# VectorE sums more pairs of the last two segments, takes three more first passes, and two copying transfers go

### Which function is being tuned?

```python
Wh = item_embs @ W
We = entity_embs @ W
scores = (Wh @ a1)[:, None] + (We @ a2)[None, :]
e = jnp.where(scores > 0, scores, ALPHA * scores)
e = jnp.where(adj > 0, e, NEG_BIG)
attention = jax.nn.softmax(e, axis=1)
h_prime = attention @ entity_embs + item_embs
x = _layernorm(x + jax.nn.elu(h_prime), axis=-1)
```

### What does the change do?

`on_act` gives VectorE 16 first passes of the last segment's 23 tiles with a share of 0.3, and 13 with 0.42. The fifth segment's pairs 5 and 6 (tiles 37 to 40) are summed by VectorE; its pair 1, which two transfers copied, is added up by TensorE. In the last segment VectorE sums pairs 5, 6, 8 and 9 (tiles 52 to 55 and 58 to 61) where it summed 5 and 9. The joins start at tile 48 and not 55, and the sum of the fifth segment is taken up at tile 55 and not 49.

```diff
-ON_ACT = [0.57, 0.92, 0.9, 0.7, 0.68, 0.42]
+ON_ACT = [0.57, 0.92, 0.9, 0.7, 0.68, 0.3]
...
-JOIN_AT = 13
+JOIN_AT = 6
...
-ADDED_PAIRS = [[], [], [], [], [1], [0, 1, 2, 3, 4, 7]]
-ACCUMULATORS = [0, 0, 0, 0, 2, 3]
+ADDED_PAIRS = [[], [], [], [], [], [0, 1, 2, 3, 4, 7]]
+ACCUMULATORS = [0, 0, 0, 0, 0, 3]
 LATE_PAIRS = [0, 0, 0, 0, 0, 4]
-SUMMED_PAIRS = [[], [], [], [], [], [5, 9]]
+SUMMED_PAIRS = [[], [], [], [], [5, 6], [5, 6, 8, 9]]
...
-SUMS_UP_AT = 7
+SUMS_UP_AT = 13
...
             def add_up_sums(segments):
 
-                for q, s in enumerate(SUM_SEG):
-                    if s not in segments or q in MERGE[1:]:
-                        continue
+                taken = [(q, s) for q, s in enumerate(SUM_SEG) if s in segments and q not in MERGE[1:]]
+                for n, (q, s) in enumerate(taken):
...
                     for half in range(HALVES):
-                        at = (q % 2 * HALVES + half) * P // 4
+                        at = (n % 2 * HALVES + half) * P // 4
```

### What did one profiled run look like?

The page is one execution under the profiler, slowest core; times in us unless marked ns, Lnnn a source line. Parts: engine busy times, 40 slices in busy tenths (PEclk is TensorE's granted clock), DMA queues, the critical chain, the costliest instruction groups (busy, mean ns, idle before and its releaser), DMA issues.

```text
span 187.3 us, 3439 instructions; the slowest of 8 cores (184.9 to 187.3 us)
## 1 busy us (share of the span) xinstructions
PE 145.8 (78%) x1053; PEld 42.2 (23%) x1053; DVE 136.7 (73%) x266; ACT 133.6 (71%) x138; POOL 38.4 (21%) x62
## 2 busy tenths in 40 slices
PE   1404352699879977997998989989999999999800
PEld 0103201212312232222321222232223222223300
DVE  3398666675598979996899698942526449899493
ACT  3001562686899779997889979899998998883240
POOL 7996000200000000000000020000188952600000
PEclk9999999999999999999999999999999999999985
DMA  3999999999999999999999997001079999940001
GB/s 39 222 185 167 191 264 179 171 174 172 172 171 182 178 184 156 172 176 169 174 171 180 151 147 255 10 5 10 0 297 197 193 198 203 185 82 3 0 2 56
DMA packets 7020, 27.37 MB, mean 146 GB/s; under 512 B 1026, under 2 KB 1114, under 8 KB 5978
## 3 DMA queue, kind: packets, MB, share of 16 engines
q0 software_dynamic: 6048, 24.38, 72.2%
q1 hardware_dynamic: 810, 2.76, 5.7%
q10 hardware_dynamic: 144, 0.00, 0.0%
HBM read 36.49 MB, written 0.26 MB: 196 GB/s over the span
## 4 chain that ended last, share of the span: by engine, by line
PE 46%; DVE 23%; issue 13%; DMA 12%; ACT 2%; DVEq 1%; another core or an unknown queue 1%; POOL 1%; ACTq 0%; POOLq 0%
PE acc L667 21%; DMA mask<-adj 12%; PE z L640 12%; DVE largest L905 7%; PE acc_den L682 6%; DVE mask L889 4%; PE z L610 2%; PE z L652 2%; DVE t_raw L837 2%; DVE largest L833 2%; DVE probs L947 2%; PE acc_den L699 2%; DVE largest L913 1%; DVE t_max L925 1%
## 5 line engine op out<-in xcount | busy, mean ns | idle before, releaser
L474 ACT ACTIVATE z<-s_row,t 128x1024 f32<-128x1024 f32 x45 | 50.2, 1115 | 8.5 <-DVE t_max L925 5.7
L667 PE MATMUL acc<-probs,ent_sb 128*32 128x512 f32 x400 | 51.3, 618 | 0.0
L481 ACT ACTIVATE probs<-z,t 128x1024 f32<-128x1024 f32 x38 | 41.3, 1104 | 5.6 <-PE z L652 4.1
L640 PE MATMUL z<-mask,score_weights 128*128 128x512 bf16 x130 | 37.8, 397 | 4.7 <-ACT z L474 4.2
L889 DVE TENSOR_SCALAR mask<-mask,w_col 128x1024 bf16<-128x1024 bf16 x65 | 28.7, 488 | 6.7 <-DMA mask<-adj 6.5
L905 DVE TENSOR_TENSOR largest<-largest,mask 128x2048 bf16<-128x2048 bf16 (+1 forms) x23 | 26.5, 1152 | 0.6 <-DVE mask L889 0.3
L682 PE MATMUL acc_den<-probs,pick 128*6 128x512 f32 x168 | 22.7, 596 | 0.0
L947 DVE SCALAR_TENSOR_TENSOR probs<-s_row,t_neg,z 128x1024 f32<-128x1024 f32 x12 | 15.3, 1278 | 7.2 <-PE z L640 7.2
L640 PEld LDWEIGHTS z<-mask,score_weights 128*128 128x128 bf16 x130 | 9.4, 99 | 37.7 <-issue 33.9
L947 DVE SCALAR_TENSOR_TENSOR mask<-s_row,t_neg,z 128x1024 f32<-128x1024 f32 x8 | 10.1, 1279 | 9.6 <-PE z L640 9.5
L484 ACT ACTIVATE probs<-probs,t_col 128x1024 f32<-128x1024 f32 x12 | 13.7, 1144 | 4.3 <-DVE probs L947 4.2
(11 more groups left out here) (117 smaller groups left out, 131.9 us busy)
## 6 DMA issues: line engine op xcount, KB each, us to landing
mask<-adj POOLq DMA_DIRECT2D x9, 512.0 KB, 45.1
mask<-adj POOLq DMA_DIRECT2D x4, 1024.0 KB, 59.4
mask<-mask POOLq DMA_DIRECT2D x8, 512.0 KB, 5.4
mask<-adj POOLq DMA_DIRECT2D x3, 1280.0 KB, 66.1
mask<-probs POOLq DMA_DIRECT2D x6, 512.0 KB, 7.5
mask<-adj POOLq DMA_DIRECT2D x10, 256.0 KB, 59.0
mask<-adj POOLq DMA_DIRECT2D x2, 768.0 KB, 57.3
ent_sb<-ent SPq DMA_DIRECT2D x1, 1216.0 KB, 11.8
```

The source lines that it names most:

```text
L474: nc.scalar.activation(scores(u % Z_SLOTS), s8_row[:], ACT.Relu, bias=t_8[:, k:k + 1]).then_inc(relu_made, 1)
L481: ins = nc.scalar.activation(probs_of(k), scores(slot), ACT.Exp, bias=t_2[:, k:k + 1])
L640: mm = pe.matmul(z[:, slot, half], score_weights[:], mask[:, k, half_cols(half)], start=not BY_ACT[k], stop=True, skip_group_check=True)
L667: mm = pe.matmul(acc[half * F + at:half * F + at + F // 2, :], ent_sb[:, k, at:at + F // 2], probs_of(k)[:, half_cols(half)], start=(k == ...
```

### How fast was the old version?

| | before |
|---|---|
| time, median of 3 runs | 188.0 us (187.84 to 188.13) |
| the profiled execution | 188.88 us, span 187.3 us on the slowest core |
| spans of the eight cores | 184.9 to 187.3 us |
| busy: PE, VectorE, ScalarE, GpSimd | 145.8, 136.7, 133.6, 38.4 us |
| the chain of waits by engine | PE 46%, VectorE 23%, issue 13%, DMA 12% |
| L947, VectorE's first pass | x20, 1.28 us each |
| L474 and L481, ScalarE's two passes | 1.12 and 1.10 us each |
| L484, ScalarE's Exp behind VectorE | x20, 1.14 us each |

### What happened to the run time?

Change in run time: +5.8%.

The changed kernel takes 198.94 us (median of 4 runs, 198.67 to 199.25) against 188.06 us, a ratio of 1.0576 with a 95% interval of 1.0553 to 1.0598: 10.9 us slower. The inserted lines moved the code: what was L947, L961, L1032 and L1037 (first pass, sum, rescaling, joining) is now L946, L960, L1031 and L1036.

A forecast was written before the change was run, and what follows sets the result against it. VectorE was to replace TensorE as the bound: its last sum ends at 172.9 us, not 170.98, costing 1.9 us, about 1.4 net after closing products done while waiting, giving 189.4 us, 8 in 10 between 186.0 and 191.2.

The forecast's parts named there:

- The lengths of VectorE's instructions: VectorE from tile 56's scores on: first passes 1.2 us a step, sums 1.15 a step, joins 0.60.
- the early joins: Joins now starting at tile 48: claimed to fall into VectorE's idle time, perhaps freeing it further.
- TensorE would have the scores of tile 56 ready near 153.2 us, 1.7 earlier: Last segment: TensorE reaches tile 56's scores 1.7 us sooner; VectorE's remaining work is counted from there.
- slack of VectorE around 130 us: VectorE only 3.61 us busy in 125 to 135; the fifth segment's three sums were to fall into this idle time.
- VectorE's last stretch: From tile 56's scores to tile 61's sum: 19.7 us of VectorE work, ending at 172.9 where it ended at 170.98.
- closing products done while TensorE waits win back 0.5 us: Kernel's end: part of the closing products done while waiting wins back some of 1.9 us, leaving about 1.4 net.
- The gains forecast for TensorE and ScalarE: TensorE: four denominator groups gone after 125 us, 3.4 us; ScalarE: one pass for two on three tiles, some 3 us.
- The prediction's rival: VectorE keeps up, TensorE's 3.4 us shows less GpSimd's wait: about 185.8 us; faster by over 0.2% had chance 0.32.

### Why was the prediction wrong?

The prediction said 189.4 us with a range to 191.2; measured were 198.9 us. The direction and the engine were right: slower, because VectorE becomes the bound and the last sum comes too late. The size was wrong by a factor of eight (1.4 us forecast, 10.9 measured), by two steps.

**The main cause of the measured loss.** Between tile 41 and the end of the scored work VectorE got three more first passes and seven more sums, 12 us, and on the slowest core it stood still for about 7.1 us more beside GpSimd. It is busy in 29.9 of the 30 us from 150 to 180, and its last sum, which TensorE needs for the denominators, ends at 181.8 us where it ended at 171.0. The forecast had 172.9. Of the 8.9 us between forecast and measurement, 1.3 are a later start of the last segment's `t_max` reduction, 5.9 a later first pass of tile 56 and 1.7 a longer last stretch behind it. Each thing that takes work or waiting from VectorE gives time back: with GpSimd's entity additions left out the changed kernel takes 5.2 us less, with three first passes given back to ScalarE 4.6 us less, with both 9.2 us less (a ratio of 1.0086 to the kernel before in place of 1.0576), with four sums given back to TensorE 4.0 us less. (Differences are ratios to the kernel before, on the scale of its 188.1 us.)

**The lengths of VectorE's instructions: the first step that failed.** The prediction took a sum at 1.15 us a step and a join at 0.60, from rows in which hardly any of them ran beside a GpSimd addition. The change puts nine rescalings and joins and three sums between 147 and 169 us, among GpSimd's additions, and there two of the sums took 1.87 and 2.40 us and a rescaling up to 2.11. The prediction even noted that the early joins would fall into idle time, and did not ask what GpSimd does in it. With the additions left out each is back at 1.22 and 0.69 us, and 5.2 us come back; left out of the kernel before they bring nothing (ratio 1.0002, 0.9969 to 1.0035). So the 5.2 us were created by the placing. One sign could be read before the change: beside an addition the kernel's small L1027 took 0.68 us, where it takes 0.16 alone.

**"TensorE would have the scores of tile 56 ready near 153.2 us, 1.7 earlier": the second step that failed.** This moved TensorE's old timetable forward by the groups it no longer does, as if nothing else could hold it. In fact those scores began at 159.65 us, 5.2 later than before. The first pass of tile 56 began 36.1 us after the start of the `t_max` reduction, and still 34.0 with the additions left out, where the forecast, counted from that reduction at 123.05 us of the kernel before, had 30.2. TensorE runs at most a few tiles ahead of the exponentials, those need the first passes, and the sums and joins stand between them on an engine that takes its work in order. One place shows it whole, the changed kernel around tile 44, VectorE and ScalarE and TensorE (start us, us, instruction, idle before and releaser):

```profile
134.51 1.22 DVE L960 TENSOR_TENSOR mask<-mask,probs 128x1024 f32<-128x1024 f32 x1
...
135.83 1.04 PE L640 MATMUL z<-mask,score_weights 128*128 128x512 bf16 x4
...
137.53 1.32 DVE L1008 TENSOR_SCALAR no_edge<-t_all 128x8 f32<-128x8 f32 x1
...
139.30 2.47 DVE L946 SCALAR_TENSOR_TENSOR mask<-s_row,t_neg,z 128x1024 f32<-128x1024 f32 x2
...
140.67 1.15 ACT L484 ACTIVATE mask<-mask,t_col 128x1024 f32<-128x1024 f32 x1 [3.44 <-DVE mask L946]
...
141.97 1.06 PE L667 MATMUL acc<-mask,ent_sb 128*32 128x512 f32 x8 [2.02 <-ACT mask L484]
```

The scores of tile 44 begin at 135.83. Tile 44 was ScalarE's before and is VectorE's now, and its first pass stands behind a new sum (1.22 us) and the guards' arithmetic, stretched from 2.1 to 3.7 us by GpSimd. It starts at 139.30; ScalarE idles 3.44 us and TensorE 2.02. What the prediction called slack of VectorE around 130 us was time in which it stood ready for the next score. The kernel before, VectorE's first pass of tile 43:

```profile
132.52 1.28 DVE L947 SCALAR_TENSOR_TENSOR mask<-s_row,t_neg,z 128x1024 f32<-128x1024 f32 x1 [4.73 <-PE z L640]
```

It waited 4.73 us for that score and took it at once. Filling such time can delay the next score's pass. How much of the stall at tile 44 is the new sum's and how much the moved first pass's was not measured apart.

**VectorE's last stretch was sized right.** Seven first passes, seven sums, two joins, the entity sum and two steps for rows without edges were put at 19.7 us. Without the additions they took 19.8 (159.62 to 179.39), with them 21.4. Only the start was wrong, and with the additions the lengths. The forecast that closing products done while TensorE waits win back 0.5 us was right too: from the last sum to the end the slowest core took 15.8 us and not 16.3.

**The gains forecast for TensorE and ScalarE were real and could not show.** TensorE and ScalarE had less to do: behind 125 us the denominator products took TensorE 7.9 us in place of 10.5, and ScalarE was busy 130.9 us in the whole span in place of 133.6. TensorE turned it into waiting: 5.5 us for the exponentials and 1.7 for the last sum. The prediction's rival, 185.8 us if VectorE keeps up, needed VectorE's instructions to overlap more than counted; they overlapped less.

**Whether the early joins help stays open.** The prediction counted on them to fill idle time. Moved back to tile 55 in the changed kernel they raised the time by 1.6 us (ratio 1.0663 in place of 1.0576, with intervals that overlap), and a part of that is TensorE's clock: on the slowest core its closing products ran at a granted 0.54 to 0.60, behind 2.56 us of idling. The time from `t_max` to the last sum did not move (57.9 to 59.4 us, against 57.4 to 58.9).

What stays open: with additions left out and three first passes given back, 1.6 us (0.5% to 1.2%) remain, of which 1.3 lie between `t_max` and the last sum. The place of the fifth segment's sums before tile 44, the last segment's two extra pairs or the early joins may be what is left; none was undone on top of the other two.

### What carries over to other kernels?

Before moving work to an engine that looks half idle, write its instructions between the ones that other engines wait for: idle time in front of a hand-over is latency kept free, and an engine that works in order spends it for everybody. Before moving an instruction with two SBUF inputs on VectorE, look at what GpSimd does in the same microseconds; its length in another stretch is not its length there. And when a bound moves, the freed engine's old timetable, shifted forward, is no estimate: its starts must be rebuilt from the new bound.

### What did the runs show of the hardware that was not expected?

- A VectorE tensor_tensor with both inputs in SBUF, begun during a GpSimd addition of 1.17 us or up to 0.35 us ahead of its recorded start, ended 0.56 us (128x512) to 1.09 us (128x1024) after that addition did: 0.68 became 0.85 to 2.11 us, 1.22 became 1.87 and 2.40.
- Small instructions were held as well: a tensor_scalar on 128x8 values took 1.32 us against 0.17, a scalar_tensor_tensor on 128x48 0.68 against 0.21. With the additions left out the first is back at 0.17; the second stays at 0.68, beside the one addition that is kept.
- The recorded start of a GpSimd addition is uncertain. Its recorded length is 0.88 us behind a transfer issue of 0.53 to 0.57 us and 1.17 us behind one of 0.88, and it mostly ends 0.88 to 0.92 us after that issue does. The 1.42 us of the addition at 160.96 us in the kernel before is thus no sign of waiting for VectorE: at 146.61 us, with VectorE idle, one took 1.49. Which of two colliding instructions goes first is not shown by these runs.
- TensorE's granted clock fell to 0.60 and 0.54 after 2.56 us without work, and its group of ten closing products took 2.64 us in place of 1.46.
- GpSimd's issuing of transfers, 0.86 us each, did not hold VectorE: beside it the rescalings took 0.69 us.
